# Laying out a neighbour mask by bit number, with dense packing products and shared memory for bias rows

### What is the reference?

```python
# graph step (A = adj, X = layernorm(x))
mask = A != 0
pri = -jnp.arange(N, dtype=jnp.float32)
scores = jnp.where(mask, pri, neg_inf)
vals, idx = jax.lax.top_k(scores, 25)
valid = vals > neg_inf
feats = jax.vmap(lambda x, i: x[i])(X, idx)
agg = jnp.where(valid[..., None], feats, neg_inf).max(axis=2)
degree = mask.sum(axis=-1)
agg = jnp.where((degree <= 25)[..., None], jnp.maximum(agg, 0.0), agg)
x = x + relu(concatenate([X, agg], -1) @ W + b)
# feed-forward step on layernorm(x)
sw = softmax((xm @ W_slice.T + b_slice) / temp)      # 8 heads, 64 slices
st = einsum('bhnc,bhng->bhgc', fx, sw) / (snorm + 1e-05)
ot = hydra(st)                                       # projections, convolution, scan, gate
x = x + einsum('bhgc,bhng->bhnc', ot, sw) @ out_w.T + out_b
```

### Which lines change?

The mask tile gets the shape 128 x 8 x 256 and holds the columns by bit number: Sign reads the adjacency rows with a step of eight elements and writes densely, Square goes over the new tile, and each packing product reads 256 elements that lie side by side instead of 256 elements that are eight apart. Four bias rows that had tiles of their own (each a row on partition 0) now lie in one tile, on partitions 0, 32 and 64; `ones` becomes 128 x 128, and each bias product takes the row of `ones` on the partition of its bias row.

```diff
-        ones = sb("ones", [1, P])
+        ones = sb("ones", [P, P])
...
-        wg_b = sb("gnn_b", [1, C])
+        bias_rows = sb("bias_rows", [P, CONV])
+        blog, convb = bias_rows[0:1, 0:DI], bias_rows[32:33, :]
+        wg_b, bout = bias_rows[64:65, 0:C], bias_rows[64:65, C:2 * C]
...
-        blog = sb("blog", [1, DI])
...
-        convb = sb("convb", [1, CONV])
...
-        bout = sb("bout", [1, C])
...
-        mask = sb("mask", [P, N], BF16)
+        mask = sb("mask", [P, SEG, NSEG], BF16)
...
-                nc.scalar.activation(mask[:, :], adj_t[:, :], ACT.Sign).then_inc(adj_used, 1)
+                nc.scalar.activation(mask[:, :, :], adj_t[:, :].rearrange("p (g e) -> p e g", e=SEG), ACT.Sign
+                                     ).then_inc(adj_used, 1)
                 act.drain()
-                nc.scalar.activation(mask[:, :], mask[:, :], ACT.Square).then_inc(masked, 1)
+                nc.scalar.activation(mask[:, :, :], mask[:, :, :], ACT.Square).then_inc(masked, 1)
...
-                mm(bank[7][:, 0:C], ones[:, :], bout[:, :], start=False, stop=True).then_inc(final_psum, 1)
+                mm(bank[7][:, 0:C], ones[64:65, :], bout, start=False, stop=True).then_inc(final_psum, 1)
...
-                columns = mask[:, :].rearrange("p (g e) -> p e g", e=SEG)
                 for e in range(SEG):
-                    last = mm(bank[7][:, C:2 * C], pack[:, e, :], columns[:, e, :], start=(e == 0), stop=(e == SEG - 1))
+                    last = mm(bank[7][:, C:2 * C], pack[:, e, :], mask[:, e, :], start=(e == 0), stop=(e == SEG - 1))
...
-                    mm(bank[4][:, 0:C], ones[:, :], wg_b[:, :], start=False, stop=True).then_inc(gnn_psum, 1)
+                    mm(bank[4][:, 0:C], ones[64:65, :], wg_b, start=False, stop=True).then_inc(gnn_psum, 1)
...
-                    mm(bank[5][:, :], ones[:, :], blog[:, :], start=False, stop=True).then_inc(logits_psum, 1)
+                    mm(bank[5][:, :], ones[0:1, :], blog, start=False, stop=True).then_inc(logits_psum, 1)
...
-                    last = mm(dst, ones[:, :], convb[:, c0:c1], start=False, stop=True)
+                    last = mm(dst, ones[32:33, :], convb[:, c0:c1], start=False, stop=True)
```

More of the change, by code:

```diff
@@ L408, in _ @@
                 (wg[:, :, :], gnn_w.rearrange(chunks, p=P)),
-                (wg_b[:, :], gnn_b),
+                (wg_b, gnn_b),
                 (wfx[:, :, :], wfx_t.rearrange(chunks, p=P)),
@@ L415, in _ @@
                 (conv_bc[:, :], conv_w.partition_broadcast(G)),
-                (convb[:, :], conv_b),
+                (convb, conv_b),
                 (dt_b[0:H, :], dt_bias),
@@ L426, in _ @@
                 (w_out[:, :, :], out_w_t.rearrange(chunks, p=P)),
-                (bout[:, :], out_b),
+                (bout, out_b),
             ):
@@ L713, in _ @@
             v.wait_ge(setup_psum, 3)
-            v.tensor_tensor(blog[:, :].rearrange("p (h g) -> p h g", h=H),
+            v.tensor_tensor(blog.rearrange("p (h g) -> p h g", h=H),
                             bank[5][0:1, :].rearrange("p (h g) -> p h g", h=H),
```

### Where does the old version spend its time?

The page is one execution under the profiler, slowest core; times in us unless marked ns, Lnnn a source line. Parts: engine busy times, 40 slices in busy tenths (PEclk is TensorE's granted clock), DMA queues, the critical chain, the costliest instruction groups (busy, mean ns, idle before and its releaser), DMA issues.

```text
span 4240.2 us, 39680 instructions
## 1 busy us (share of the span) xinstructions
PE 2818.5 (66%) x7792; PEld 1412.5 (33%) x7792; DVE 3106.9 (73%) x5765; ACT 1446.8 (34%) x4940; POOL 3064.3 (72%) x3252
## 2 busy tenths in 40 slices
PE   4455556665668666676677666677667776777668
PEld 1222223332334333342333333333333332334336
DVE  6767768867778767787777877777768787778643
ACT  2333433433333433343333342333423343333220
POOL 6777777777777777777777777777777777777740
PEclk6666667776777777777676776767677776678677
DMA  7555555555555565555555665556555555555533
GB/s 248 161 176 162 164 172 161 164 192 175 175 173 185 187 195 176 174 180 194 178 175 171 194 202 173 175 170 198 187 187 176 172 189 187 169 173 182 164 112 102
DMA packets 342740, 747.27 MB, mean 176 GB/s; under 512 B 73195, under 2 KB 189551, under 8 KB 326128
## 3 DMA queue, kind: packets, MB, share of 16 engines
q0 software_dynamic: 153600, 419.64, 32.9%
q1 hardware_dynamic: 170480, 291.64, 20.0%
q10 hardware_dynamic: 18432, 33.56, 2.1%
HBM read 660.67 MB, written 83.89 MB: 176 GB/s over the span
## 4 chain that ended last, share of the span: by engine, by line
POOL 31%; PE 23%; DVE 14%; issue 13%; ACT 6%; DVEq 6%; DMA 4%; ACTq 2%; SPq 1%; POOLq 0%
POOL sb_gathered L583 31%; DVE sb_agg L761 8%; PE bank L1211 5%; DVEq L763 5%; PE bank L1150 4%; ACT sb_expo L986 3%; DMA sb_gathered<-normed_table,sb_indices 2%; PE bank L1138 2%; PE bank L1231 1%; PE bank L1284 1%; PE bank L1268 1%; PE bank L1212 1%; ACTq L979 1%; DMA sb_sw_cur<-turned_weights 1%; ACT sb_swt_out L997 1%
## 5 line engine op out<-in xcount | busy, mean ns | idle before, releaser
L583 POOL DMA_INDIRECT sb_gathered<-normed_table,sb_indices x3200 | 3052.5, 954 | 1020.4 <-issue 984.3
L761 DVE TENSOR_REDUCE sb_agg<-sb_gathered 128x256 f32<-128x6400 f32 x128 | 1404.6, 10974 | 8.0 <-DMA sb_gathered<-normed_table,sb_indices 8.0
L1211 PE MATMUL bank<-sb_gnn_w,sb_h_t 128*128 128x256 f32 x1024 | 470.1, 639 | 729.0 <-ACT sb_h_t L1026 729.0
L986 ACT ACTIVATE sb_expo<-bank,sb_head_neg 128x64 f32<-128x64 f32 x1024 | 304.5, 323 | 1328.8 <-DVE sb_head_neg L738 1328.8
L1211 PEld LDWEIGHTS bank<-sb_gnn_w,sb_h_t 128*128 128x128 f32 x1024 | 316.7, 324 | 835.7 <-ACT sb_h_t L1026 769.0
L1150 PE MATMUL bank<-sb_mask,sb_pack 128*128 128x256 bf16 x1024 | 483.8, 630 | 51.8 <-ACT sb_mask L980 50.5
L997 ACT ACTIVATE sb_swt_out<-bank 128x128 f32<-128x128 f32 x512 | 134.4, 277 | 925.2 <-PE bank L1157 925.2
L1160 PE MATMUL bank<-sb_sw,sb_xn 128*128 128x512 f32 x512 | 384.2, 895 | 0.0
L1206 PE MATMUL bank<-sb_ident,sb_agg_f 128*128 128x128 f32 x256 | 70.1, 366 | 415.9 <-DVE sb_agg_f L764 415.7
L1231 PE MATMUL bank<-sb_wlog,sb_xn_t 128*128 128x512 f32 x512 | 265.9, 644 | 60.6 <-ACT sb_xn_t L1037 60.6
L641 DVE TENSOR_SCALAR sb_indices<-sb_first 128x25 uint32<-128x25 f32 x128 | 25.7, 201 | 341.8 <-DMA sb_gathered<-normed_table,sb_indices 341.5
(11 more groups left out here) (198 smaller groups left out, 3664.6 us busy)
## 6 DMA issues: line engine op xcount, KB each, us to landing
sb_adj_t<-in_adj SPq DMA_DIRECT2D x128, 1024.0 KB, 6.6
sb_gathered<-normed_table,sb_indices POOLq DMA_INDIRECT x3200
turned_weights<-sb_swt_out ACTq DMA_DIRECT2D x128, 256.0 KB, 4.9
sb_sw_cur<-turned_weights SPq DMA_DIRECT2D x112, 256.0 KB
sb_x_t<-in_x SPq DMA_DIRECT2D x128, 128.0 KB, 6.3
sb_xn_t<-normed_table SPq DMA_DIRECT2D x128, 128.0 KB, 6.1
x_rows<-sb_x SPq DMA_DIRECT2D x128, 128.0 KB
sb_ln_x<-in_x SPq DMA_DIRECT2D x112, 128.0 KB
```

Source lines behind the costliest of these rows:

```text
L583: pool.indirect_dma_start(out=gathered[:, s, k * C:(k + 1) * C], out_offset=None, in_=tables[own], in_offset=bass.IndirectOffsetOnAxis(ap= ...
L761: v.tensor_reduce(agg[:, :], gathered[:, s, :].rearrange("p (k c) -> p c k", k=S), AX_X, ALU.max).then_inc(gather_free, 1)
L986: last = nc.scalar.activation(expo[:, cols], bank[5][:, cols], ACT.Exp, bias=head_neg[:, h:h + 1], accum_out=head_sum[:, h:h + 1])
L1211: mm(bank[4][:, 0:C], h_t[:, k, :], wg[:, k, :], start=(k == 0), stop=False)
```

### How fast was the old version?

| | |
|---|---|
| median of 3 runs (lowest to highest) | 4236.76 us (4232.39 to 4241.39) |
| the profiled execution: time, span | 4242.06 us, 4240.2 us |
| busy: PE, PEld, DVE, ACT, POOL | 66%, 33%, 73%, 34%, 72% |
| mean granted TensorE clock | 0.712 |
| chain that ended last: POOL, PE, DVE, issue | 31%, 23%, 14%, 13% |
| on that chain: packing products (L1150), graph product (L1211) | 4%, 5% |

### Did it help?

Run time stayed within half a per cent, down by 0.41%.

| | before | after |
|---|---|---|
| median of 14 runs (lowest to highest) | 4238.42 us (4232.39 to 4244.0) | 4221.74 us (4212.56 to 4229.18) |
| profiled execution: span | 4240.2 us | 4224.0 us |
| packing products, 8 a tile (busy in all) | 483.8 us | 191.6 us |
| Sign, one a tile (mean) | 1.91 us | 3.94 us |
| GpSimd's waits for VectorE | 36.1 us | 18.3 us |

The ratio of after to before is 0.9959, with a 95% interval of 0.9952 to 0.9967: 17 us faster, where 29 us were forecast and the range held.

A forecast was written before the change was run, and what follows sets the result against it. GpSimd, issuing 3200 gathers in turn, was taken to bound the kernel. From 4236.8 us, 27 us of waits and 2 us before the first gather came off, giving 4208 us, 8 times in 10 between 4197 and 4230 us.

The forecast's parts named there:

- GpSimd's issuing bounds the kernel, and only its waits can be won: GpSimd issues 3200 gathers one after another, waiting only for its own issuing and, 36.1 us in all, for VectorE.
- Of 36.1 us of waits for VectorE, 27 us go: In ten mixing tiles a batch, packing 2 us shorter lets VectorE free gather buffers earlier; about 27 us saved.
- Some slowing of Sign is hidden beside the graph product: Sign, 1.90 us, now reads with a step of eight beside a GNN product longer than both mask passes; no size given.
- With Sign at twice its time and products that gain little, each of the 35 waits grows by 1.9 us, 66 us in all: Strongest opposing case: Sign doubles to 3.8 us, products gain little, waits grow, giving 4303 us; slower had chance 0.08.
- 2 us come off before the first gather: Before the first gather, the first packing product lies on the way to the first indices; about 2 us saved.
- A less busy TensorE is granted a lower clock: A smaller loss: TensorE does less, is granted a lower clock and gives back part of the 27 us; no separate chance.
- The bias rows change no product's size: In the bias products, the new bias rows leave every product's size unchanged; no time was counted for them.

### Why was the prediction nearly right, and what took a third of the gain?

The main cause: with the mask's columns lying side by side, the eight packing products of a tile take 1.05 to 1.89 us in place of 3.8 us, and in the tiles that carry mixing steps VectorE then frees the gather buffers earlier for GpSimd, whose gathers set the pace. A real wait is what GpSimd waits for VectorE beyond the 0.30 us that lie between any two gathers. The real waits fell from 25.6 us to 8.4 us, and the kernel by 17 us. The mask is the cause: with the new bias rows alone the kernel took 4239.18 us beside 4241.65 us, a ratio of 0.9996. Its real waits were 19.8 us with the mask as before, so the size of the fall, read from single profiled executions, is 11 to 17 us.

The stepped Sign that the layout needs takes 3.94 us in place of 1.91 us and gives back 7 to 10 us. With Sign read densely (which leaves the columns out of bit order, so that 25 other neighbours are gathered) the kernel took 4215.16 us beside 4241.65 us, a ratio of 0.9936 (0.9923 to 0.995) where the change has 0.9959, and GpSimd's real waits were gone. The clock had a part in this. Before and after the change, GpSimd's real waits lie behind the scan tiles, in which VectorE scans the slices of a batch; there 16 mixing products stand between the packing and VectorE. They took 3.67 us at a granted clock of 0.50 in all seven scan tiles before, and 2.0 us at 0.96 to 1.00 in five of the seven with the dense Sign. Why the clock was higher there is open. At one of the five scans with real waits before, the clock of these products was 0.50 in all three kernels, and GpSimd's wait still went from 5.33 to 2.67 us with the change and to the ordinary 0.30 us with the dense Sign.

- *GpSimd's issuing bounds the kernel, and only its waits can be won.* Right. From its first to its last gather GpSimd went on at about 1.25 us a gather in all profiles, and the four kernels with Sign and the products each stepped or dense rank in time as they rank in GpSimd's real waits (0.1, 8.4, 25.6 and 62.8 us). The products became 292 us shorter in all; 17 us came off the time. Most of the rest turned into idle time: TensorE's wait for the mask grew from 50.5 to 195.9 us, its wait for the neighbour maximum from 415.7 to 493.2 us, and VectorE's wait for gathered rows from 341.5 to 376.0 us.
- *Of 36.1 us of waits for VectorE, 27 us go.* The term was mis-sized: 30 of the 35 waits were the ordinary 0.30 us between two gathers, so only 25.6 us could go. They lay in five gaps, one behind the scan in each of five batches, and not spread over ten mixing tiles a batch. Of the 25.6 us, 17.2 us went. With a dense Sign the kernel did gain the 27 us, but that is partly luck: 25.5 us are these waits, and the first gather came 2.8 us earlier.
- *Some slowing of Sign is hidden beside the graph product.* This is the step that failed: the sum of the forecast has no term for what is not hidden. In the scan tiles of the kernel after, the graph product and its bias row end 4.6 to 5.1 us after the start of Sign, and the two mask passes after 5.9 us (3.9 us before). TensorE waits 0.9 to 1.4 us there where it had not waited, and 195.9 us for the mask in the whole kernel, where it waited 50.5 us. The other outcome that the forecast named, Sign at twice its time with products that gain little, came about in its first half only: the products gained 1.9 to 2.7 us and Sign lost 2.0 us of which a part was hidden.
- *With Sign at twice its time and products that gain little, each of the 35 waits grows by 1.9 us, 66 us in all.* Too much: with Sign stepped and the products as before, the kernel lost 34 to 37 us. Its real waits grew by 37 us, in seven gaps of 1.3 to 13.3 us and not in 35.
- *2 us come off before the first gather.* 0.8 us came, and not by the step that was forecast. The first Sign took 2.0 us longer and the first eight products 1.9 us less, which leaves nothing; the kernel with the new bias rows alone also began its gathers 0.9 us earlier (32.33 us against 33.24 us). With a dense Sign the first gather came at 30.42 us.
- *A less busy TensorE is granted a lower clock.* It did not show: the mean granted clock was 0.712 before and 0.726 after, and in the scan tiles it was the same or higher.
- *The bias rows change no product's size.* Nothing speaks against it: alone they gave a ratio of 0.9996 (0.9986 to 1.0005).

The 4221.74 us lie inside the range of 4197 to 4230 us, but the gain of 17 us is well under the 29 us of the sum, which counted ordinary gaps as waits and left out what the stepped Sign costs.

### What carries over to other kernels?

Before a wait is counted as time to be won, take from it the gap that the engine leaves anyway: count the waits, multiply by the ordinary gap, and look where the long ones lie. A layout that lets one engine read side by side moves the stepped access to the engine that writes or reads it before; price that engine's pass at its stepped time, and lay it against the work that it should hide behind. A saving on an engine that is off the limit pays only in the few tiles where that engine holds up the one that sets the pace.

### What did the runs show of the hardware?

Reading with a step of eight elements about doubled ScalarE's pass: 2048 int32 elements took 3.94 us against 1.91 us, with dense or stepped products behind it alike. Eight bf16 products of 256 columns with a step of eight took 3.77 us at a granted clock of 0.50 (1.2 GHz), 3.78 us at 0.86 and, as the first products of the kernel before, 3.77 us at 1.00 (2.4 GHz), so here the clock made no difference. Lying densely they took 1.89 us at 0.50 and 1.05 us at 1.00. The first eight of the kernel after are an exception that stays open: 1.87 us, though the granted clock of their stretch is 1.00. The dense products at the two levels:

```profile
2747.40:2749.30 1.90, 1.88 (x9) 1.10 (x9) 1.49 (x7) 0.00 (x0) 1.29 (x3) 0.50 0.55 153
2790.40:2791.50 1.10, 1.06 (x9) 0.78 (x9) 0.86 (x5) 0.00 (x0) 0.94 (x1) 1.00 0.51 121
```

These are two stretches of the kernel after, each around one tile's packing products (stretch and its length, busy time and instructions of PE, PEld, DVE, ACT and POOL, the granted clock, DMA share, GB/s).

The Trainium skill, in "Advanced Engine Details and Errata", section "SBUF Cachelines", says that SBUF is read in lines of 16 bytes and that an access pattern that meets a new line with every element pays a penalty. By that rule both the bf16 mask with a step of eight (16 bytes) and the int32 rows with a step of eight (32 bytes) pay. The runs agree: the one cost TensorE 3.77 us against 1.89 us at the same clock, the other cost ScalarE 3.94 us against 1.91 us. How long a line is, no run here shows.
